# Packing the pair products of a recommendation tower: 12 columns in five pieces per side in place of 11 columns in nine

### What does this kernel compute?

```python
def reference(dense_ctx, ids, tbl_0, ..., tbl_49, W_top1, b_top1, W_top2, b_top2, W_top3):
    e = jnp.stack([tbl_0[ids[:, 0]], ..., tbl_49[ids[:, 49]]], axis=1)   # (2048, 50, 16)
    i, j = np.triu_indices(50, k=1)
    z = jnp.einsum('bid,bjd->bij', e, e)[:, i, j]                        # (2048, 1225)
    h = jnp.concatenate([z, dense_ctx], axis=1)                          # (2048, 1241)
    h = jnp.maximum(h @ W_top1 + b_top1, 0.0)                            # 512
    h = jnp.maximum(h @ W_top2 + b_top2, 0.0)                            # 256
    return h @ W_top3                                                    # (2048, 1)
```

### What does the change do?

The packed layout has 12 columns in place of 11. Before, four pieces of 11 columns took the rows from 6 on below each group's start, and five small pieces of 5x5 the corners, nine in all for each side. Now five pieces take the rows of a group of 12 columns whole: 49x12, 37x12, 25x12, 13x12 and 1x1. They sum to 125 partitions, as before; with the two of the dense features 127. The first layer takes 144 matmuls for a tile in place of 132, the weights and `z` grow by a column, and the memset of unused places at partitions 96 to 127 starts at column 1 in place of 5. Rows times columns moved per side are 1489 in place of 1335, in packets of 64 samples.

```diff
-ST = 11
-TOP = 5
+ST = 12
+NCOL = NF - 1
 PIECES = []
 _p = 0
-for _g in range(4):
-    _r = ST * _g + TOP + 1
-    PIECES.append((_r, NF - _r, ST * _g, ST, _p, 0))
-    _p += NF - _r
-TOP_P = _p
-for _g in range(5):
-    PIECES.append((ST * _g + 1, TOP, ST * _g, TOP, TOP_P + TOP * (_g // 2), TOP * (_g % 2)))
-DENSE_P = TOP_P + 3 * TOP
+for _c in range(0, NCOL, ST):
+    PIECES.append((_c + 1, NCOL - _c, _c, min(ST, NCOL - _c), _p, 0))
+    _p += NCOL - _c
+DENSE_P = _p
 DENSE_R = 2
 DENSE_K = ND // DENSE_R
 KP = DENSE_P + DENSE_R
-NCOL = NF - 1
...
-                    nc.vector.memset(z[96:128, :, TOP:, :], 0.0).then_inc(w1_ready, 1)
+                    nc.vector.memset(z[96:128, :, 1:, :], 0.0).then_inc(w1_ready, 1)
```

### What did one profiled run look like?

The page is one execution under the profiler, slowest core; times in us unless marked ns, Lnnn a source line. Parts: engine busy times, 40 slices in busy tenths (PEclk is TensorE's granted clock), DMA queues, the critical chain, the costliest instruction groups (busy, mean ns, idle before and its releaser), DMA issues.

```text
span 702.6 us, 18809 instructions
## 1 busy us (share of the span) xinstructions
PE 414.2 (59%) x8592; PEld 372.1 (53%) x8592; DVE 217.9 (31%) x351; ACT 163.9 (23%) x293; POOL 348.7 (50%) x342
## 2 busy tenths in 40 slices
PE   2665452035656576766756657775656654673576
PEld 1554351024556576655756556765656552673576
DVE  3664791006050432415060524234030303033000
ACT  2225220002122321312123312112133221132221
POOL 6676757747545544647455555645565625000000
PEclk9855555555576769787686788776888785776778
DMA  8822122101302212121302222111102020110110
GB/s 270 306 66 72 34 65 50 41 5 20 93 7 45 71 36 76 23 66 18 87 13 46 70 44 68 26 34 24 28 7 46 6 44 6 41 29 22 34 42 1
DMA packets 63135, 36.55 MB, mean 52 GB/s; under 512 B 52160, under 2 KB 58704, under 8 KB 62928
## 3 DMA queue, kind: packets, MB, share of 16 engines
q1 hardware_dynamic: 50580, 32.06, 15.2%
q0 software_dynamic: 10752, 2.77, 4.6%
q10 hardware_dynamic: 1724, 0.52, 0.3%
HBM read 24.26 MB, written 0.13 MB: 35 GB/s over the span
## 4 chain that ended last, share of the span: by engine, by line
PE 46%; issue 23%; another core or an unknown queue 11%; SPq 8%; ACT 7%; DVE 3%; DMA 2%; ACTq 0%; DVEq 0%
PE mlp_ps L574 17%; PE look_ps L541 10%; PE gram_ps L564 9%; SPq L294 8%; PE mlp_ps L597 6%; ACT gram L663 3%; PE gram_ps L541 2%; PE mlp_ps L605 1%; ACT looked L679 1%; DMA z_both<-gram 1%; DVE onehot L388 1%; DVE w_sb L514 1%; ACT z_both L703 1%; ACT split L691 1%
## 5 line engine op out<-in xcount | busy, mean ns | idle before, releaser
L363 POOL DMA_INDIRECT emb<-tbl,gidx x336 | 348.3, 1036 | 246.2 <-PE gram_ps L564 132.9
L574 PE MATMUL mlp_ps<-z_both,w_sb 127*128 127x128 f16 x2112 | 171.9, 254 | 22.5 <-issue 18.7
L564 PE MATMUL gram_ps<-turned 32*64 32x50 f16 x4096 | 81.2, 218 | 167.4 <-issue 108.6
L388 DVE TENSOR_SCALAR onehot<-ids_bc,rows 125x2048 f16<-125x2048 f16 (+1 forms) x144 | 96.8, 699 | 261.3 <-remote 138.4
L574 PEld LDWEIGHTS mlp_ps<-z_both,w_sb 127*128 127x128 f16 x2112 | 159.0, 116 | 28.1 <-issue 22.6
L564 PEld LDWEIGHTS gram_ps<-turned 32*64 32x64 f16 x4096 | 59.8, 124 | 189.0 <-issue 123.0
L541 PE MATMUL look_ps<-parts,onehot 125*128 125x64 f16 x1836 | 100.8, 222 | 81.4 <-issue 32.5
L541 PEld LDWEIGHTS look_ps<-parts,onehot 125*128 125x128 f16 x1836 | 89.4, 118 | 90.6 <-issue 51.2
L663 ACT ACTIVATE gram<-gram_ps 114x784 f32<-114x784 f32 x64 | 52.6, 822 | 108.4 <-remote 71.0
L426 DVE SCALAR_TENSOR_TENSOR z_both<-z_both 127x1408 f16<-127x1408 f32 x16 | 26.0, 1625 | 150.6 <-ACT z_both L703 148.2
L713 ACT ACTIVATE h<-mlp_ps,b_sb 128x128 f32<-128x128 f32 x64 | 20.1, 364 | 176.7 <-PE mlp_ps L574 148.0
(11 more groups left out here) (25 smaller groups left out, 68.3 us busy)
## 6 DMA issues: line engine op xcount, KB each, us to landing
ids_bc<-ids_dram SPq DMA_DIRECT2D x28, 512.0 KB
emb<-tbl,gidx POOLq DMA_INDIRECT x336
z_both<-gram SPq DMA_DIRECT2D x31, 121.0 KB
z_both<-w SPq DMA_DIRECT2D x1, 2816.0 KB
z_both<-gram SPq DMA_DIRECT2D x31, 90.8 KB
z_both<-gram SPq DMA_DIRECT2D x155, 6.2 KB
z_both<-gram SPq DMA_DIRECT2D x31, 60.5 KB
gram<-small SPq DMA_DIRECT2D x2, 512.0 KB, 4.2
```

The lines of the kernel that those rows point to most:

```text
L363: pool.indirect_dma_start(emb[:, t % TPC, f, :], None, big[f], bass.IndirectOffsetOnAxis(ap=gidx[:, t, f:f + 1], axis=0)).then_inc(gathere ...
L388: nc.vector.tensor_scalar(onehot[0:TP, (SOFF[q] + k) % RING, 0:cnt, :], ids_bc[0:TP, q % IDS_BUFS, 0:cnt, :], rows[0:TP, size, k:k + 1], N ...
L564: last = nc.tensor.matmul(gram_ps[STEP * a:STEP * (a + 1), r, i * NF:(i + 1) * NF], turned[p, t % 2, b * NF:b * NF + STEP], buf[p, t % 2, ...
L574: return nc.tensor.matmul(mlp_ps[n // 2][:, n % 2, :], w1_sb[0:KP, k, w, n * 128:(n + 1) * 128], z_parts[0:KP, t % 2, x, k, :], start=(k = ...
```

### How fast was the old version?

| | |
|---|---|
| median of 3 runs | 702.09 us (699.99 to 705.29) |
| profiled execution, its own time | 704.36 us |
| its span | 702.6 us |
| granted TensorE clock, mean | 0.718 of full speed |
| TensorE matmuls busy | 414.2 us (59%) |
| GpSimd busy | 348.7 us (50%) |
| VectorE busy | 217.9 us (31%) |
| ScalarE busy | 163.9 us (23%) |
| queue of SyncE and its transfers (q1) | 50580 packets, 32.06 MB, 15.2% of 16 engines |
| chain that ended last | TensorE 46%, issue 23%, another core or an unknown queue 11%, SyncE's queue 8%, ScalarE 7%, VectorE 3% |

### What was predicted before the run?

The prediction took the drain to be bound by the issue of packing transfers: 702.1 - 16 (drain) + 4 (last tile and start) - 6 (middle, net) = 684 us, with a range of 669 to 699.

### Faster or slower?

Slower: a run takes 3.8% more time than it did.

The changed kernel takes 730.55 us in the median (727.25 to 734.4, 10 runs), the kernel before 703.82 us in the same comparison: a ratio of 1.0377, 95% interval 1.0337 to 1.0417. It is 3.8% slower. The profiled execution has a span of 727.0 us against 702.6 us.

What follows compares the result with a forecast made beforehand.

Steps and rivals of the forecast that it cites:

- an issue costs the same for any piece: Drain: SyncE's packing issues cost about 0.8 us each, large or small; 8 fewer take away about 6.4 us per tile.
- The drain per tile: Last chunk's drain: about 5.3 us less per tile for three tiles, minus 16 us.
- The floor in that forecast: Drain: ScalarE through with the tile before at 658.82, plus 0.88 us for matmuls, gives 659.7 against 664.8 us.
- The last tile: End of drain: no packing gain; pays 0.88 us for matmuls twice and 12/11 of both splits (0.13 and 0.15 us).
- The middle: Twelve tiles before the drain: extra matmuls against shorter packing, taken as minus 6 us net, the least certain term.
- plus 10 us for 12 matmuls more: Middle, twelve tiles: TensorE's 12 extra first-layer matmuls cost up to 0.88 us a tile, plus 10 us.
- minus 17 us for the shorter packing: Middle: SyncE packs about 9 us, not 15; id loads start earlier, TensorE is disturbed less; 1.4 us a tile, minus 17.
- net minus 6: Middle: what the forecast took for extra matmuls and shorter packing together, minus 6 us.
- The way to the other side that was named: Middle: TensorE's lost time follows 11% more rows, about 1.3 us a tile, plus 16; ends at 712 us; slower 0.08.

### Why was the prediction wrong?

The forecast was 684 us (669 to 699) against 702.1 us; measured were 730.55 us against 703.82.

**The cause of the measured outcome.** The change makes the kernel 3.8% slower because one of its new pieces has 37 rows, a number that no number from 2 to 16 divides, and is moved at the pace of a single transfer engine. Its 444 packets of 256 B go at 18 GB/s, 14.2 ns each, and the issue behind it waits 7.0 us for them, on both sides of every tile. In the drain, the last chunk, where ScalarE waits for the packed tile, ten issues take 20.1 us where 18 took 15.1. With only those 37 rows cut into 36 and 1 the kernel took 691.62 us, 2.4% faster than before, and the issue behind was 0.8 us; with the old kernel's 44 rows cut into 43 and 1 it took 788.5 us, 11% slower, with 6.65 us behind the 43 rows (one run).

The Trainium skill, page DMA: Bandwidth & Descriptors, section on why a DMA increments its semaphore by 16 and not by 1, states that a transfer is split over the largest number of engines up to 16 that divides the outermost sizes (other than 1) of both its sides. By that rule 37 or 43 rows go on one engine, 36 rows on 12, and the old 44, 33, 22 and 11 rows on 11 each. The traces agree for 37 and 43 (18 GB/s flat, 0.08 of the 16 engines busy). So do the packet counts of SyncE's queue, which carries 31 sides, if each engine with a share adds one packet: with 37 rows cut into 36 and 1 that rule makes 23 more engines a side (12 for the 36 rows and 12 for the single row, by its columns, in place of 1), 713 in all, and the count went from 54982 to 55695, which is 713; with 44 cut into 43 and 1 it makes one more, 31 in all, and the count went from 50580 to 50611; with the four large pieces all cut it makes 74 more, 2294 in all, and the count went from 54982 to 57276. A prime number alone isn't the trouble: the issue behind the 13 rows took 0.58 us.

**The step that failed: an issue costs the same for any piece.** The forecast took 0.8 us for each issue of a packing transfer, "almost the same for large and small pieces", and 8 issues less as 6.4 us less per tile. That price was read from pieces of 44, 33, 22, 11 and 5 rows and held for the new 49, 25, 13 and 1 rows too; the issue that waits for the 37 rows broke it. The price of an issue was a price without a queue in front of it. The mean share of the transfer engines shows nothing of it, 15.2% before and 15.7% after: a mean over 16 engines can't show one of them full.

**The drain per tile.** The forecast was 5.3 us less per tile for three tiles (its own rows, 659.7 against 664.8 us, give 5.1). It came out as 4.5 and 5.3 us more in the two tiles where the whole loop repeats (25.32 to 29.83 us, 24.70 to 29.97 us). The floor in that forecast, ScalarE through with the tile before about 12 us after the last copy of products, was nearly right: 11.2 us in the changed kernel's trace (652.66 to 663.83). With the 37 rows cut the same two tiles took 19.58 and 21.14 us, that is 5.7 and 3.6 us less than before, but the third took 38.05 against 37.15. Without the long wait the drain gave about half of the 16 us forecast, 8.4 us in three tiles, with 12 issues and not 10.

**The last tile.** It was to gain nothing from the packing and pay about 1 us for its matmuls and split. It paid 13.1 us, the largest single item. SyncE's and ScalarE's queues issue a side there at the same time, and their 37-row pieces meet on the same engine: ScalarE's issue behind its 37 rows took 14.59 us, about 2 x (84 + 444) packets at 14.2 ns = 15.0 us, where 84 is the share of the 49-row piece if seven engines carry it (an estimate; where that piece moves, the highest slice reads 125 GB/s, seven times 18). ScalarE copies nothing while it waits, so the layers of the tile before waited too. With the 37 rows cut this tile paid 1.3 us, close to the forecast.

**The middle.** Before the drain, the forecast had plus 10 us for 12 matmuls more in each of twelve tiles and minus 17 us for the shorter packing, net minus 6. In single traces the 11th split came 10.4 us earlier than before in the changed kernel and 3.2 us earlier with the 37 rows cut; with 18 issues in the new layout it came 10.3 us later. Of that the first split was already 1.6, 4.0 and 2.9 us late, so the stretch between the two gained 12.0 and 7.3 us and lost 7.4. The loss is near the plus 10 of the matmuls, and the two gains have the sign of the net term. But the reason given, a shorter packing, can't be it in the changed kernel, where packing was 5 us longer. Why its middle gained is open: in its trace the wait of TensorE for nothing that the profile shows, before the products' matmuls between 160 and 540 us, fell from 70.1 to 55.8 us, but it also fell, to 56.0 us, where 18 issues were kept. TensorE's granted clock in that stretch was 0.75 before and where 18 issues were kept, 0.77 with the 37 rows cut and 0.78 in the changed kernel; whether as cause or as consequence isn't shown. With the 37 rows issued last, where packing takes as long, the gain between the two splits was 1.9 us in place of 12.0. These are single traces, and no run isolated it. With the 37 rows cut the ratio of 0.976 came close to the forecast 684 / 702.1 = 0.974, but in part by luck: three tiles of the drain gave 8.4 us in place of 16, and another 3.4 us came between the 11th and the 12th split (24.41 against 27.83).

**The way to the other side that was named.** The forecast gave slower 8%, by 11% more traffic disturbing TensorE in the middle, with 712 us. The sign came true and the mechanism didn't: the same traffic with the 37 rows cut took 2.4% less time than the kernel before.

### What carries over to other kernels?

Before pieces of a transfer are merged or resized, look at the number of rows of each for its largest divisor up to 16, as well as at how many issues and bytes there are: one row taken off the piece of 37 was worth 6% of this kernel. Each further issue has its price too: with a row taken off all four large pieces the kernel took 716.1 us, against 691.62 with the 37 rows alone cut. When an issue is long in the chain of waits, look at the transfer in front of it, and when the rate stands flat (here at 18 GB/s) while the busy share is near zero (here 0.08), ask whether one engine is the limit. A transfer issued by an engine that also computes can hold up the computing: one issue of ScalarE in the last tile took 14.59 us, and the layers that it copies waited behind it.

### What did the runs show of the hardware that was not expected?

- One transfer engine moves packets of 256 B from `gram` to `z` at 18 GB/s, 14.2 ns each. The waits behind single-engine pieces follow the packets in front: 444 gave 6.20 us (37 rows issued last of a side), 473 gave 6.65 us (43 rows), and 444 behind a just issued 49-row piece gave 7.0 us.
- The number of engines can be read off the packet count of a queue: cutting one row off the 44, off the 37, and off all four large pieces raised it by exactly 31, 713 and 2294, which is 31 sides times the 1, 23 and 74 engines more that the divisors up to 16 give.
- The wait is put on the issue that follows, whatever its size: it stood at 25 rows, at one row, at 49 rows, and at the small dense transfer (6.1 us with the 37 rows issued last).
- Two issuing queues don't give two such engines: with both at work on a side each, the issue behind the 37 rows took 14.59 us in place of 7.0.
